# Leaving out the matrix products on ones in front of the stages

## The diff under test

The table `BUSY`, the function `keep_busy` and its eleven call sites are removed. Everything else stays, in the same order.

```diff
-BUSY = {"bias": 4, "norm 2": 4, "block 1": 8, "block 2": 8, "block 3": 10, "block 4": 10, "block 5": 10,
-        "block 5 rounding": 4, "block 5 output": 6, "block 6": 16, "block 7": 10, "block 7 half": 20}
...
-            def keep_busy(name, bank):
-                for _ in range(BUSY[name]):
-                    nc.tensor.matmul(ps[:, bank, :], ones_bf[:], bc(ones_bf[:].unsqueeze(1), [P, 4, P]), start=True,
-                                     stop=True)
...
             transposes(0, (0, 1))
-            keep_busy("bias", 3)
...
             values(1, 0, 4)
-            keep_busy("norm 2", 0)
             transposes(2, (2, 3))
...
-            keep_busy("block 1", 7)
             transposes(3, (0, 1))
...
-            keep_busy("block 2", 6)
             turned_and_projected(4, (0, 1), yT[0], "w1", (2, 3))
...
             for t in range(4):
                 gate_up(t)
-            keep_busy("block 3", 7)
             transposes(5, (0, 1), (1,))
...
-            keep_busy("block 4", 6)
             turned_and_projected(6, (0, 2), yT[1], "wq1", (3, 4))
...
-            keep_busy("block 5", 0)
             spread_max(0)
-            keep_busy("block 5 rounding", 0)
             transposes(7, (0, 1))
...
             spread_max(4)
-            keep_busy("block 5 output", 6)
...
-            keep_busy("block 6", 6)
             turned_and_projected(8, (2, 3), yT[1], "wq2", (4, 5))
...
             for half in range(2):
-                keep_busy(("block 7", "block 7 half")[half], 4)
                 transposes(9, (2, 3), (half,))
```

## The computation

```python
def _layernorm(x, axis=-1, eps=1e-05):
    m = jnp.mean(x, axis=axis, keepdims=True)
    v = jnp.var(x, axis=axis, keepdims=True)
    return (x - m) / jnp.sqrt(v + eps)
...
B, S, H, I = (2, 512, 128, 384)
...
def act_qdq(x):
    qmax = 2.0 ** (ACT_BITS - 1) - 1.0
    scale = jnp.maximum(jnp.max(jnp.abs(x)) / qmax, 1e-12)
    return jnp.clip(jnp.round(x / scale), -qmax - 1.0, qmax) * scale
```

## Baseline

| | before |
|---|---|
| time, median of 3 runs | 488.69 us (488.24 to 491.46) |
| span of the profiled execution | 484.9 us |
| TensorE products busy | 352.2 us (73%), 1,962 instructions |
| TensorE weight loads busy | 214.1 us (44%) |
| VectorE busy | 363.8 us (75%) |
| ScalarE busy | 206.1 us (42%) |
| GpSimd busy | 65.0 us (13%) |
| the products on ones (L384) | 110 instructions, 34.7 us busy |

### Profiler output for the unedited kernel

How to read it: one execution, slowest core, us unless ns; L and a number is a source line. 1 busy time by engine, 2 the same in 40 slices (tenths; PEclk the granted TensorE clock), 3 DMA queues, 4 the chain that set the end, 5 groups by cost and what they waited for, 6 DMA issues and landing times. The chain is left out here.

```text
span 484.9 us, 5562 instructions
## 1 busy us (share of the span) xinstructions
PE 352.2 (73%) x1962; PEld 214.1 (44%) x1965; DVE 363.8 (75%) x977; ACT 206.1 (42%) x307; POOL 65.0 (13%) x61
## 2 busy tenths in 40 slices
PE   2968889959874667656445689997860196999875
PEld 2737665934361010100113447786320163777643
DVE  6687960687989979899588856775489876577875
ACT  3034315003413989888346234444256103454410
POOL 4292013260045000000000100000000000000000
PEclk9999979977986998978859889999895589898879
DMA  8200000000000000000000000000000000000001
GB/s 309 78 1 0 2 2 0 1 0 0 1 2 0 0 2 0 1 0 1 1 0 1 0 2 0 1 1 0 2 0 0 0 0 0 2 2 0 1 0 43
DMA packets 3225, 5.54 MB, mean 11 GB/s; under 512 B 174, under 2 KB 2427, under 8 KB 3195
## 3 DMA queue, kind: packets, MB, share of 16 engines
q1 hardware_dynamic: 3198, 5.20, 2.9%
HBM read 4.67 MB, written 0.52 MB: 11 GB/s over the span
## 5 line engine op out<-in xcount | busy, mean ns | idle before, releaser
L634 PE MATMUL ps<-wide,wpad 128*32 128x512 f32 x308 | 50.2, 713 | 36.1 <-ACT wide L874 35.9
L968 POOL TENSOR_TENSOR rstd<-veps,minus_half 128x4 f32<-128x4 f32 x22 | 22.3, 1015 | 400.6 <-DVE veps L1052 400.6
L420 PE MATMUL ps<-kbig,qT 128*128 128x308 f32 (+1 forms) x128 | 53.1, 510 | 3.2 <-DVE probs L1168 1.7
L874 ACT ACTIVATE wide<-wide 128x2048 f32<-128x2048 f32 (+1 forms) x27 | 48.8, 1838 | 13.7 <-DVE wide L1418 13.2
L448 PEld LDWEIGHTS ps<-vbig,pT 128*128 128x128 f32 (+2 forms) x400 | 46.5, 191 | 15.1 <-ACT pT L794 13.0
L448 PE MATMUL ps<-vbig,pT 128*128 128x27 f32 (+3 forms) x400 | 48.7, 273 | 6.0 <-ACT pT L794 5.6
L794 ACT ACTIVATE pT<-ps 128x512 f32<-128x512 f32 (+1 forms) x80 | 28.6, 437 | 49.5 <-PE ps L431 49.5
L786 ACT ACTIVATE probs<-probs 128x308 f32<-128x308 f32 (+1 forms) x64 | 33.8, 529 | 32.1 <-DVE probs L1168 32.1
L1418 DVE TENSOR_SCALAR wide<-qT,textT 128x512 f32<-128x512 f32 x104 | 45.8, 510 | 1.1 <-ACT wide L874 0.7
L1165 DVE TENSOR_REDUCE smax<-ps 128x4 f32<-128x308 f32 (+1 forms) x64 | 35.3, 552 | 14.9 <-PE ps L420 8.4
L634 PEld LDWEIGHTS ps<-wide,wpad 128*32 128x32 f32 x308 | 6.7, 116 | 77.8 <-ACT wide L874 77.6
(11 more groups left out here) (257 smaller groups left out, 632.9 us busy)
## 6 DMA issues: line engine op xcount, KB each, us to landing
blob<-blob_dram SPq DMA_DIRECT2D x2, 896.0 KB, 9.9
blob<-blob_dram SPq DMA_DIRECT2D x1, 640.0 KB, 6.1
blob<-blob_dram SPq DMA_DIRECT2D x1, 580.0 KB, 7.1
x_sb<-x_dram SPq DMA_DIRECT2D x1, 512.0 KB, 4.3
out_dram<-x_sb SPq DMA_DIRECT2D x2, 256.0 KB, 2.3
blob<-blob_dram SPq DMA_DIRECT2D x1, 443.5 KB, 5.0
blob<-blob_dram SPq DMA_DIRECT2D x1, 416.0 KB, 4.7
maskT_words<-mask_dram SPq DMA_DIRECT2D x1, 77.0 KB
```

The costliest lines, as they stand in the source:

```text
L420: ins = nc.tensor.matmul(out, qT[:, tile(t)], kbig[a][:, b, h0:h1, :], start=True, stop=not masked)
L634: ins = nc.tensor.matmul(ps[32 * j:32 * j + 32, 5 + b, :], wpad[:, ROWS - 1 - i:ROWS - 1 - i + 32], hid[g % 2][:, j, :], start=(i == 0), s ...
L874: nc.scalar.activation(hid[g % 2][:, 0:k, :], pre[g % 3][:, 0:k, :], ACT.Tanh).then_inc(s.tanh_ready, 1)
```

## On the chip

Change in run time: +2.9%.

Without the products on ones the kernel takes 502.80 us (median of four runs, 500.75 to 504.14) against 488.47 us before (four runs, 486.26 to 491.46), 14.3 us more. The ratio is 1.0286, with a 95% interval of 1.0247 to 1.0325. Further runs of the kernel before, taken beside the experiments, gave medians of 489.21 us (13 runs) and 488.83 us (17 runs). The mean granted clock of TensorE fell from 0.873 to 0.801 in the profiled executions.

The account below looks back on a forecast made before the run. The prediction saw a chain of VectorE, TensorE, then ScalarE or VectorE, with the removed products holding up TensorE's clock: 12 us lost, less 1 gained, less about 3 bound by other engines, +8 us, 496.7 us, range 489.5 to 503.

Parts of the forecast that it names:

- 12 us lost: Whole kernel: sum of the terms for real products slowed by TensorE's lower clock without the products on ones.
- 1 us of delays taken away: Before block 6, norm 2 (0.7 us) and block 3 (0.5): removed products no longer delay; direct gain about 1 us.
- That the 34.7 us of removed work is no gain: Removed products mostly run while TensorE would wait for y, so their 34.7 us busy time is not gained.
- The three long groups of products, 3, 2.5 and 2 us: Groups of 7.13, 5.42 and 6.45 us: half of each runs at half speed, losing about 3, 2.5 and 2 us.
- Norm 2, 3 us lost less 0.7 us of delay taken away: Sixteen products of 7.13 us lose about 3 us at the lower clock; 0.7 us of delay before norm 2 goes.
- Blocks 1 and 2, nothing: Blocks 1 and 2: the clock is down again when the real work comes, so no loss.
- The first stage with blocks 3 and 4, 1 us together: First stage, blocks 3 and 4: a loss of 1 us together.
- Blocks 5 and 6, 2.5, 2, 1.4 and 0.5 us: Groups of 5.42 and 6.45 us lose 2.5 and 2; four projections before block 6 1.4; attention behind perhaps 0.5.
- Block 7, 1.5 us: Block 7's last half, about 2 us of products at the end, loses 1.5 us.
- The deduction of 3 us because ScalarE and VectorE bound part of the stretches: Whole sum: about 3 us taken off the loss because ScalarE and VectorE bound part of these stretches.

## Afterwards

### Why the prediction was right in its direction and short in its size

The main cause: without the products on ones TensorE's real products at the head of the stages run at the lower clock, 1.2 GHz, until the clock rises. What is left of TensorE's work was busy for 28.7 us more in the traces of before and after, and with other engines waiting for part of it the kernel took 14.3 us more (488.5 to 502.8). With all 110 products kept in place but cut to 2 columns the kernel took 502.7 us, so it is their work that mattered and not their presence. The twelve gate products of block 5 took 5.42 us in the four traces that had the wide products ahead of them, and 7.28, 8.29, 7.96 and 8.06 us in the four that had not.

The prediction said +8 us, to 496.7 us, with a range of 489.5 to 503: 12 us lost, less 1 us of delays taken away, less 3 us for stretches bound by other engines. The measured 502.8 lies inside the range by 0.2 us, so the direction and the mechanism were right, and that the range held was partly luck. Slower by over 1% had a chance of 0.76, and that is what came.

The kernel was traced eight times, with different groups of the products on ones left out. What a stage lost is given below as the mean length of its stretch in the traces without its products less the mean in those with them. Single lengths in such a group lie up to 4.6 us apart, so only the large losses are firm.

- **That the 34.7 us of removed work is no gain: right.** TensorE's waits took its place. Before block 5 it now waits 4.60 us for the maximum, where it had worked 4.47 us on ones and waited 0.34.
- **The three long groups of products, 3, 2.5 and 2 us: near.** They came to 2.0 (7.13 to 9.13), 1.9 (5.42 to 7.28) and 1.9 us (6.45 to 8.37) in the two traces of before and after; without the ones the gate products varied between 1.9 and 2.9 us more. By the prediction's own working, half of each group at half the speed, the terms would have been 3.6, 2.7 and 3.2 us, further off.
- **Norm 2, 3 us lost less 0.7 us of delay taken away: wrong in its sum.** The stretch behind attention 0 showed no difference in the mean (0.0 us; 0 to 2.5 us above the kernel before with the products, 0.9 to 1.4 us without). The transposes did come 1.3 us earlier after attention 0 (4.35 us behind its end instead of 5.63); the rest of the 1 us of delays was not measured apart. And the four products on ones raised the clock in time only in some executions: with them the sixteen products took 7.13 us in two traces and 8.60, 9.08 and 8.99 us in three; without them 9.13, 9.40 and 9.16 us.
- **Blocks 1 and 2, nothing: right.** With only their sixteen left out the kernel took 488.8 us, a ratio of 0.9999 (0.9965 to 1.0033). The reason given, that the clock is down again, holds for block 1. Before block 2 it was up in one trace, with 1.98 us for the projections instead of 3.47, and the stretch was no shorter.
- **The first stage with blocks 3 and 4, 1 us together: the step that failed most.** They measured 1.4, 2.0 and 1.4 us, 4.7 us in sum, the last of them, with attention 1, from one trace in the main (2.8 us, against 0.4 and 0.3 us in two others). The prediction gave no row for this term. Block 3 is the firm part: it took 38.44 or 38.45 us in four of the five traces with its products and 39.99 in the fifth, and 40.6 to 40.9 us in the three without. VectorE works for most of it, 32.4 of the 38.45 us, and as long without the products on ones, but its waits grew by the 2.4 us that the stretch grew in the first trace without them: from 0.8 to 2.6 us for what ScalarE makes of TensorE's products (`sig`), and from 1.6 to 2.2 us for TensorE's last products. So a slower TensorE still shows: the granted clock was 0.50 and 0.66 where it had been 1.00, and a group of eight transposes took 1.97 us in place of 1.09.
- **Blocks 5 and 6, 2.5, 2, 1.4 and 0.5 us: near in sum.** 6.4 us were forecast before the deduction, and the traces give 5.6 us. With these 36 products alone left out the kernel took 497.5 us, 8.7 us more, while its trace has 2.5 us in attention 2, which the prediction had not looked at.
- **Block 7, 1.5 us: right.** 1.7 us by the traces, and 2.0 us for the kernel with these and those of blocks 1 and 2 left out (491.2 us).
- **The deduction of 3 us because ScalarE and VectorE bound part of the stretches: wrong.** It was a guess with no row behind it, and nothing had to be taken off these terms: for blocks 5 and 6 the traces show 5.6 of the 6.4 us, for block 7 all of it. In the two traces of before and after, with the products on ones left out of the busy time, blocks 5 and 6 grew by 8.0 us for 8.8 us of slower products, but block 3 by 2.4 us for 5.5 and block 7 by 1.7 us for 3.6. So other engines do hide part of the slower products in blocks 3 and 7, but the terms had not counted that part.

The Trainium skill, "TensorE: Matmul & The Clock Gate", section "Part 1: The HAM clock gate", says that the array's default is the throttled clock and that recent activity releases it, and that the moment of release varies from run to run because the hardware's observation runs freely against the program. The traces agree with the first, by the 0.50 granted through TensorE's wait before block 5, and with the variation: the same sixteen products behind the same four on ones took 7.13 us in one execution and 9.08 us in another. The reason for the variation no run here shows. The prediction took the clock of one trace as the rule for each place.

What stays open: put back alone, block 5's and 6's products gave 4.7 us; left out alone, they cost 8.7 us. And with the 28 products at the start, before norm 2, in block 3 and before block 4 they gave about 12 us together, where the two groups alone gave 4.7 and 2.8. The intervals of the ratios, each about 0.5% to either side where one group was put back alone, leave room for part of that. The traces of the three kernels with only one of the two groups show attention 2 2.5 us longer, and those with both or neither do not; why, they don't show.

### What to carry to other kernels

Work that nobody reads can be worth its place where TensorE waits: judge it by the pace of the real products behind it (time divided by count, at 0.45 or at 0.9 us here), not by its own busy time. Here such products served where the wide work came close behind and other engines waited for it; sixteen of the 110, with waits of 2.3 and 4.3 us between them and the wide products, were worth nothing. And take the size of a clock effect from several executions: the traced execution of one kernel here was 3.3 us above the median of its runs, and single stages scattered by up to 4.6 us.

### What the runs showed of the hardware that was not expected

A busy TensorE was not enough to hold the higher clock. In attention 2 of the kernel before, a stretch in which TensorE has no idle time was granted 0.66 on the mean, behind one that was granted 1.00:

```profile
410.72:415.72 5.00, 4.56 (x32) 3.73 (x33) 2.84 (x6) 2.94 (x8) 0.00 (x0) 1.00 0.02 5
415.72:420.72 5.00, 5.00 (x20) 3.58 (x20) 1.87 (x5) 0.93 (x2) 0.00 (x0) 0.66 0.00 0
```

TensorE had worked without a pause from 413.74 us on when the clock fell at about 416 us, and worked on without one until it was at 1.00 again, before 420 us. And in the value products before norm 2, with 24 columns each and one behind the other, the pace changed from 0.25 to 0.47 us per pair between 67.3 and 70 us, in the same trace:

```profile
67.30 0.38 PE L520 MATMUL ps<-blob,ctx_rep 128*128 128x24 f32 x2
67.55 0.42 PE L520 MATMUL ps<-blob,ctx_rep 128*128 128x24 f32 x2
...
69.70 0.60 PE L520 MATMUL ps<-blob,ctx_rep 128*128 128x24 f32 x2
70.17 0.60 PE L520 MATMUL ps<-blob,ctx_rep 128*128 128x24 f32 x2
```

From 67.30 to 67.55 it is 0.25 us, from 69.70 to 70.17 it is 0.47 us for the same instructions. The clock fell while TensorE went on without a pause; just ahead, between 65 and 67.3 us, it had waited 0.68 and 0.37 us. So the four products on ones behind them began at the lower level. What made the clock fall in these two places no run here shows.
